# Another order for the first items of an attention loop, with shifts made by GpSimd and 36 idle transposes

**Profile.** One profiled execution on the slowest core, in us unless ns is written; L12 is line 12 of the kernel. 1 busy time (PEld: TensorE's weight loads), 2 busy tenths in 40 slices (PEclk: granted clock), 3 DMA queues, 4 the chain that ended last, 5 costly groups with the idle time before them and its releaser, 6 DMA issues.

```text
span 537.1 us, 11796 instructions
## 1 busy us (share of the span) xinstructions
PE 492.9 (92%) x4149; PEld 373.6 (70%) x4149; DVE 391.6 (73%) x1028; ACT 383.8 (71%) x748; POOL 249.6 (46%) x187
## 2 busy tenths in 40 slices
PE   6548989999999999999999999899899699999993
PEld 6326767777777777777777777795568576777763
DVE  4456657676766776776766776568878779999998
ACT  4568869898898898998998998735644644455561
POOL 3158656676676766676776776612710200000002
PEclk9569999999999999999999999998999989999998
DMA  7447899999979788896878999900000201111001
GB/s 201 102 89 172 146 234 226 207 241 227 193 180 161 156 170 163 129 197 152 170 171 156 167 209 184 201 1 1 2 1 1 79 1 40 41 41 39 1 2 39
DMA packets 225846, 65.73 MB, mean 122 GB/s; under 512 B 208656, under 2 KB 223360, under 8 KB 225792
## 3 DMA queue, kind: packets, MB, share of 16 engines
q1 hardware_dynamic: 223888, 64.37, 59.4%
q10 hardware_dynamic: 1904, 0.66, 0.5%
HBM read 12.58 MB, written 0.52 MB: 24 GB/s over the span
## 4 chain that ended last, share of the span: by engine, by line
PE 62%; DVE 10%; ACT 3%; issue 3%; POOL 2%; DMA 1%; DVEq 0%; ACTq 0%; POOLq 0%
PE ps L1195 16%; PE ps L1213 6%; PE ps L1215 6%; PE ps L1214 6%; PE ps L1125 3%; PE ps L1478 2%; PE ps L1480 2%; PE ps L1479 2%; PE ps L1463 2%; PE ps L1465 2%; PE ps L1464 2%; DMA ptT<-phl 1%; ACT probs L473 1%; PE ps L1279 1%; PE ps L1233 1%
## 5 line engine op out<-in xcount | busy, mean ns | idle before, releaser
L360 POOL TENSOR_TENSOR phl<-probs,phl 128x768 f16<-128x768 f32 x128 | 210.4, 1644 | 108.5 <-ACT phl L481 108.5
L774 DVE TENSOR_REDUCE neg_max<-ps 128x1 f32<-128x768 f32 x128 | 121.9, 952 | 41.3 <-PE ps L1195 41.0
L473 ACT ACTIVATE probs<-ps,neg_max 128x768 f32<-128x768 f32 x128 | 115.7, 904 | 6.7 <-DVE neg_max L774 1.9
L1195 PE MATMUL ps<-kv,qkh 128*128 128x512 f16 (+1 forms) x512 | 106.8, 332 | 12.8 <-ACT probs L473 9.6
L481 ACT CAST phl<-probs 128x768 f16<-128x768 f32 x128 | 106.5, 832 | 8.7 <-DMA ptT<-phl 5.0
L1213 PE MATMUL ps<-ptT,kv 128*128 128x256 f16 x384 | 104.7, 273 | 4.7 <-issue 1.9
L1215 PE MATMUL ps<-ptT,kv 128*128 128x256 f16 x384 | 104.7, 273 | 0.0
L1214 PE MATMUL ps<-ptT,kv 128*128 128x256 f16 x384 | 104.7, 273 | 0.0
L355 POOL TENSOR_TENSOR rstd<-var_e,minus_half 128x4 f32<-128x4 f32 (+2 forms) x14 | 14.4, 1029 | 158.0 <-DVE var_e L706 146.7
L1195 PEld LDWEIGHTS ps<-kv,qkh 128*128 128x128 f16 x512 | 47.3, 99 | 34.5 <-ACT qkh L467 8.2
L1195 PE MATMUL ps<-kv,qkl 128*128 128x512 f16 (+1 forms) x256 | 63.9, 332 | 0.0
(11 more groups left out here) (184 smaller groups left out, 942.7 us busy)
## 6 DMA issues: line engine op xcount, KB each, us to landing
ptT<-phl SPq DMA_TRANSPOSE x128, 3.5
w_in_sb<-in_L_ffn_w_in SPq DMA_DIRECT2D x8, 256.0 KB, 3.5
mid<-in_L_ffn_w_out SPq DMA_DIRECT2D x8, 256.0 KB, 3.1
w1n<-in_L_ffn_w SPq DMA_DIRECT2D x8, 256.0 KB, 2.7
w2n<-in_L_ffn_w SPq DMA_DIRECT2D x8, 256.0 KB, 2.9
w<-in_L_xattn_Wkv SPq DMA_DIRECT2D x1, 896.0 KB, 6.5
ctx_sb<-in_ctx SPq DMA_DIRECT2D x3, 256.0 KB, 6.6
w<-in_L_xattn_Wq SPq DMA_DIRECT2D x1, 448.0 KB, 3.3
```

The costliest lines, as they stand in the source:

```text
L360: pool.tensor_tensor(lo, probs[:, j, :], hi, ALU.subtract).then_inc(probs_low_ready, 1)
L473: nc.scalar.activation(probs[:, j, :], S_PS[j][:, 0:NK], ACT.Exp, bias=neg_max[:, j:j + 1], accum_out=den[:, 2 * (n % 8) + j, :]).then_inc ...
L774: nc.vector.tensor_reduce(neg_max[:, j:j + 1], S_PS[j][:, 0:NK], op=ALU.max, axis=AX.X, negate=True).then_inc(max_ready, 1)
L1195: last = mm(S_PS[j][:, lo:hi], w[:, n % 2, q], keys[:, b, lo:hi], start=start, stop=w is qkl, skip_group_check=True)
```

**Starting point.**

| what | us |
|---|---|
| median of 3 runs (lowest, highest) | 539.69 (538.38, 540.36) |
| the profiled execution: its own time, its span | 538.91, 537.1 |
| TensorE busy, share of the span | 492.9, 92% |
| VectorE, ScalarE, GpSimd busy | 391.6, 383.8, 249.6 |
| TensorE busy in 0 to 30 / 30 to 35 / 35 to 60 / 60 to 70 | 19.1 / 0.0 / 20.4 / 10.0 |
| granted TensorE clock in 15 to 20 / 25 to 30 / 30 to 35 / 35 to 40 / 45 to 50 (1.00 is full) | 0.50 / 1.00 / 0.65 / 0.50 / 1.00 |
| one maximum (L774), one exponential (L473), one cast of it (L481) | 0.95, 0.90, 0.83 |

**Computes.**

```python
x = layer_norm(x, ln_m_g, ln_m_b)            # x: ctx_1024, [4, 512, 128]
lat = layer_norm(latents, ln_l_g, ln_l_b)    # latents: layer-normed input, [4, 256, 128]
q = lat @ Wq                                 # 16 heads of 64
kv = jnp.concatenate([x, lat], axis=1) @ Wkv # 768 keys for each batch
dots = q @ k^T * scale;  attn = softmax(dots);  out = attn @ v
return out @ Wout
```

**Change tried.** The product that gives `shift` moves from VectorE to GpSimd, with the negated means made ahead by VectorE. The first keys are transposed in two parts around `pair_T(0)`. In items 0 to 2 the next query is copied after both halves of an item. Batch 3 is normalised in item 2 and its keys are made in items 3 and 4, in another PSUM bank (7). The second pair's weights are transposed in item 2 and multiplied in item 6 (before: 3 and 5). Keys go back by DMA in items 1, 3 and 5. TensorE makes 12 idle transposes behind `queries(0)` and behind the keys of items 0 and 1.

```diff
+FIRST_FILL = 12
-        KEYS_PS = (bank(5, 0, SQ), bank(4))
+        KEYS_PS = [(bank(5, 0, SQ), bank(4))] * (B - 1) + [(bank(7, 0, SQ), bank(7))]
-            return 3 if p == 1 else PAIR_ITEMS * (p - 1) + 1      # pair_T_item
+            return 2 if p == 1 else PAIR_ITEMS * (p - 1) + 1
-            return 5 if p == 1 else PAIR_ITEMS * (p - 1) + 4      # pair_AB_item
+            return 6 if p == 1 else PAIR_ITEMS * (p - 1) + 4
 SyncE, for n in range(ITEMS):
-                if n + 1 < B:
-                    keys_back(n + 1)
                 probs_T(n)
+                if n in (1, 3, 5):
+                    keys_back((n + 1) // 2)
 GpSimd:
             def keys_rstd(b, lo, hi, count):
...
+                rsqrt(rstd[:, m], var_e[:, m], key_rstd_ready)
+                pool.wait_ge(key_rstd_ready, count)
+                pool.tensor_tensor(shift[:, m], minus_mean[:, m], rstd[:, m], ALU.mult).then_inc(key_shift_ready, 1)
...
             for n in range(ITEMS):
+                if n == 1:
+                    keys_rstd(B - 1, 0, KT, B + 1)
                 probs_low(n, 0)
-                if n + 1 < B:
-                    keys_low(n + 1)
+                if n < 2:
+                    keys_low(n + 1, 0)
+                    keys_low(n + 1, 1)
+                if n in (3, 4):
+                    keys_low(B - 1, n - 3)
                 probs_low(n, 1)
-                if n == 0:
-                    keys_rstd(B - 1, 0, KT, 2 * B)
 ScalarE:
+            act.wait_ge(ln_loaded, 64)
+            keys_T(0, 0)
             pair_T(0)
-            act.wait_ge(ln_loaded, 64)
-            keys_T(0)
+            keys_T(0, 1)
...
             for n in range(ITEMS):
-                if n == 1:
+                if n == 2:
                     for k in range(2):
                         normalise_keys(B - 1, k, B + 1)
-                if n + 1 < ITEMS:
+                if LAG <= n < ITEMS - 1:
                     queries_high(n + 1)
                 exponentials(n, 0)
...
                 probs_high(n, 0)
-                if n in pairs_T:
+                if n < 2:
+                    keys_T(n + 1, 0)
+                    keys_T(n + 1, 1)
+                if n >= LAG and n in pairs_T:
                     pair_T(pairs_T[n])
+                if n in (3, 4):
+                    keys_T(B - 1, n - 3)
...
                 exponentials(n, 1)
-                if n + 1 < B:
-                    keys_T(n + 1)
                 probs_high(n, 1)
+                if n < LAG:
+                    queries_high(n + 1)
+                    if n in pairs_T:
+                        pair_T(pairs_T[n])
 VectorE:
+                step(nc.vector.tensor_scalar(minus_mean[:, part], mv[:, part, 0], -1.0, None, ALU.mult))
...
             key_stats(0, split=True)
-            key_shift(0, CT, KT, 1)
-            key_shift(0, 0, CT, 2)
             key_stats(1)
-            key_shift(1, 0, KT, 3)
-            keys_high(0, low=True)
+            keys_high(0, 0, low=True)
+            keys_high(0, 1, low=True)
             pair_AB_low(0)
+            queries_low(0)
             key_stats(2)
-            key_shift(2, 0, KT, 4)
-            queries_low(0)
             for n in range(ITEMS):
                 maximum(n, 0)
-                if n == 1:
-                    key_shift(B - 1, 0, KT, B + 1)
-                if n + 1 < ITEMS:
+                if LAG <= n < ITEMS - 1:
                     queries_low(n + 1)
...
                 maximum(n, 1)
-                if n + 1 < B:
-                    keys_high(n + 1)
+                if n < 2:
+                    keys_high(n + 1, 0)
+                    keys_high(n + 1, 1)
+                if n < LAG:
+                    queries_low(n + 1)
                 if n == 0:
                     key_stats(B - 1)
+                if n in (3, 4):
+                    keys_high(B - 1, n - 3)
 TensorE:
+            keys_T(0, 0)
             pair_T(0)
+            keys_T(0, 1)
             pair_AB(0, 0)
             pair_AB(0, 1)
-            keys_T(0)
             queries(0)
+            keep_clock(FIRST_FILL, 7)
             for n in range(ITEMS):
                 scores(n, 0)
                 if n < LAG:
                     scores(n, 1)
-                    if n != 1:
-                        queries(n + 1)
-                    keys_T(n + 1)
-                    if n == 1:
-                        queries(n + 1)
+                    queries(n + 1)
+                    if n < 2:
+                        keys_T(n + 1, 0)
+                        keys_T(n + 1, 1)
+                        keep_clock(FIRST_FILL, 7)
+                    if n in pairs_T:
+                        pe.wait_ge(pair_ab_low_ready, 1)
+                        pair_T(pairs_T[n])
                     continue
...
+                if n in (3, 4):
+                    keys_T(B - 1, n - 3)
                 scores(n, 1)
                 attend(n - LAG, 1)
```

More of the change, by code:

```diff
@@ L83, in transformer_program @@
         var_e = sb("var_e", [P, B * KT])
+        minus_mean = sb("minus_mean", [P, B * KT])
         shift = sb("shift", [P, B * KT])
@@ L363, in keys_rstd, with keys_low @@
                 pool.wait_ge(key_var_ready, count)
[L364 to L370, removed]
+                m = slice(b * KT + lo, b * KT + hi)
+                rsqrt(rstd[:, m], var_e[:, m], key_rstd_ready)
+                pool.wait_ge(key_rstd_ready, count)
+                pool.tensor_tensor(shift[:, m], minus_mean[:, m], rstd[:, m], ALU.mult).then_inc(key_shift_ready, 1)
+            def keys_low(b, k):
+                lo, hi = KEY_PARTS[k]
+                pool.wait_ge(keysT_high_ready, 2 * b + k + 1)
+                pool.tensor_tensor(ktl[:, b, lo:hi], early[:, b * NK + lo:b * NK + hi], kth[:, b, lo:hi],
+                                   ALU.subtract).then_inc(keysT_low_ready, 1)
             keys_rstd(0, CT, KT, 1)
             keys_rstd(0, 0, CT, 2)
-            keys_rstd(1, 0, KT, 4)
-            keys_rstd(2, 0, KT, 6)
+            keys_rstd(1, 0, KT, 3)
+            keys_rstd(2, 0, KT, 4)
             for n in range(ITEMS):
+                if n == 1:
+                    keys_rstd(B - 1, 0, KT, B + 1)
                 probs_low(n, 0)
-                if n + 1 < B:
-                    keys_low(n + 1)
+                if n < 2:
[3 more added lines that the diff above has]
+                    keys_low(B - 1, n - 3)
                 probs_low(n, 1)
-                if n == 0:
-                    keys_rstd(B - 1, 0, KT, 2 * B)
             def rsqrt_half(c, src_sem, count, dst_sem, dst=rstd, src=var_e):
@@ L444, in pair_AB, with keys_T @@
                 nc.scalar.copy(ab[:, p % 2, :, 0::2, :], AB_PS).then_inc(pair_ab_high_ready, 1)
[L446 to L452, removed]
+            def keys_T(b, k):
+                lo, hi = KEY_PARTS[k]
+                act.wait_ge(keysT_made, 2 * b + k + 1)
+                g = 2 - 2 * k
+                nc.scalar.activation(early[:, b * NK + lo:b * NK + hi], KEYS_PS[b][k], ACT.Identity,
+                                     bias=ln_cols[:, g + 1:g + 2], scale=ln_cols[:, g:g + 1]).then_inc(keysT_copied, 1)
             def normalise_keys(b, k, count):
@@ L715, in latents, with minus_means @@
                         stats_of(x_cur[:, QT * b + j, :], b * KT + CT + j)
+                def minus_means(part):
+                    step(nc.vector.tensor_scalar(minus_mean[:, part], mv[:, part, 0], -1.0, None, ALU.mult))
                 def latents_variance():
@@ L734, in key_stats @@
                     settle()
+                    minus_means(lat)
+                    settle()
                     latents_variance().then_inc(key_var_ready, 1)
@@ L737, in key_stats, with keys_high @@
                 settle()
-                aggregate(tok if split else slice(tok.start, lat.stop))
+                part = tok if split else slice(tok.start, lat.stop)
+                aggregate(part)
                 settle()
+                minus_means(part)
                 if not split:
-                    latents_variance().then_inc(key_var_ready, 1)
+                    step(latents_variance())
+                settle()
                 nc.vector.tensor_scalar(var_e[:, tok], mv[:, tok, 1], LN_EPS, None, ALU.add).then_inc(key_var_ready, 1)
[L744 to L758, removed]
+            def keys_high(b, k, low=False):
+                lo, hi = KEY_PARTS[k]
+                dve.wait_ge(keysT_copied, 2 * b + k + 1)
+                src = early[:, b * NK + lo:b * NK + hi]
+                nc.vector.tensor_copy(kth[:, b, lo:hi], src).then_inc(keysT_high_ready, 1)
+                if low:
+                    dve.wait_ge(keysT_high_ready, 2 * b + k + 1)
+                    nc.vector.tensor_tensor(ktl[:, b, lo:hi], src, kth[:, b, lo:hi], ALU.subtract).then_inc(keysT_low_ready, 1)
             def pair_AB_low(p):
@@ L1157, in pair_AB, with keys_T @@
                 mm(AB_PS[:, h, 1, :], wT[:, 2, :], wout_sb[r, p, :], start=True, stop=True).then_inc(pair_ab_made, 1)
```

(14 more changed lines are left out.)

**Predicted.** The start of TensorE's full work, nearly always busy from about 60 us, was taken to shift the end. 539.7 + 1.1 (item 3 later) + 0.7 (batch 3's keys) = 541.5; predicted 541.3 us, 538.2 to 544.3.

**Effect.** New time over old: 1.0060, so slower.

The changed kernel takes 541.49 us (median of 14 runs, 540.10 to 543.38); the kernel before, beside it, 538.53 us (14 runs, 536.93 to 540.36). The ratio is 1.0060, 95% interval 1.0046 to 1.0075: slower by 0.6%. The profiled execution of the changed kernel took 543.38 us with a span of 541.6 us, the highest of its runs, so its trace shows somewhat more loss than the median does.

The account below looks back on a forecast made before the run.

Parts of the forecast that it names:

- TensorE isn't the limit before 50 us: First 50 us: TensorE's largest wait, 8.0 us, is for item 1's probabilities; nearly always busy from about 60 us.
- Item 0 hardly moves: Item 0's first exponentials, 24.04 before, expected at 23.5 to 24.1; ScalarE must normalise batch 2 first, 2.5 us.
- Taking batch 3's normalising out of the gap between items 0 and 1: The 11.9 us between exponentials of items 0 and 1 lose batch 3's normalising; item 1 starts about 33.7, before 35.93.
- The serial query makes the next periods longer: Next query copied after both halves: items 1 to 2 take 8.1 to 8.9 us against 6.2, 2 to 3 6.9 against 5.65.
- item 3 begins 1.1 us later: Item 3's exponentials: 33.7 + 8.3 + 6.9 = 48.9, against 47.80 before, so 1.1 us later.
- Batch 3's keys in items 3 and 4 cost 0.7 us: Batch 3's transposes and copies partly meet a loaded TensorE and ScalarE in items 3 and 4: 0.7 us more.
- The idle transposes cost nothing and bring little clock: Idle transposes fall into waits and cost nothing; TensorE still stands idle some us after them, so little clock is expected.
- Sum 541.5: Whole kernel: 539.7 + 1.1 for item 3's later start + 0.7 for batch 3's keys = 541.5 us.
- less than 0.5% had been held likelier: Whole kernel's time against before: within 0.5% 0.50, slower by over 0.5% 0.32, faster by over 0.5% 0.18.

**Why the time came out near the forecast, though the loss was larger and two steps failed.**

The main cause of the 0.6% is the new order of the queries in items 0 to 2: ScalarE copies the next query only when both halves of an item are exponentiated and cast, so the next scores can't overlap them. With that order alone undone the changed kernel took 537.34 us instead of 541.49 (0.9986 of before, interval 0.9972 to 1.0001); with that order alone put into the kernel before, it took 543.56 us instead of 537.91 (1.0106, 1.0057 to 1.0154).

- *TensorE isn't the limit before 50 us, and the start of full work shifts the end.* Right. From item 9 to item 59 the profiled runs of before and after stay 3.50 us apart, within 0.02.
- *Item 0 hardly moves: its exponentials at 23.5 to 24.1, for 24.04.* They came at 23.06, a little earlier: right behind batch 2's normalising, where before ScalarE first stood 2.66 us for the next query.
- *Taking batch 3's normalising out of the gap between items 0 and 1 brings about 2 us.* The mechanism was right and the size too small: item 1's exponentials were expected at 33.7 and came at 31.72 (before 35.93).
- *The serial query makes the next periods longer: 8.1 to 8.9 us and 6.9 us, for 6.22 and 5.65.* Right in kind, and it is what the two single-part runs confirm. Measured: 7.75 and 7.56. In both ScalarE's own chain took about half a microsecond less than forecast (4.9 us instead of 5.5, 3.8 instead of 4.3). Item 2's scores ran at full clock, 1.2 us up to its first maximum, behind 12 idle transposes and 2.4 us of idle time; so the first period was shorter. Item 3's ran at half clock after 3.85 us idle and took 2.1 us where the 6.9 held 1.2; so the second was longer.
- *So item 3 begins 1.1 us later, near 48.9.* Wrong. It began at 47.03, 0.77 us earlier than before. Item 1's start had been put 2.0 us too late, and the two periods together came 0.1 us from their sum.
- *Batch 3's keys in items 3 and 4 cost 0.7 us, and nothing else is lost there.* Wrong. From the first exponential of item 3 to item 9 the changed kernel lost 4.3 us in the trace. What counts there isn't when ScalarE reaches item 3 but when TensorE has done its scores and starts the first product with the keys. Before, item 3's scores were finished during a wait for batch 3's copies, at full clock; in the changed kernel they start at 43.92 behind the serial query and are followed by that product at half clock. By that product's start the lead was gone (it starts 0.26 us later than before), and the 3.50 us at item 9 are these 0.26, 1.36 us of half clock, about 1.0 us of batch 3's transposes and of the wait for its copy, and some 0.8 us of longer waits in items 8 and 9.
- *The idle transposes cost nothing and bring little clock.* The first half is right: without them the kernel took 544.45 us (four runs, 540.45 to 546.72), not less. On the second the trace shows 0.9 us between items 1 and 2.
- *Sum 541.5, forecast 541.3; measured 541.49.* That the numbers meet is in part luck. The sum starts from 539.69 us, the median of three runs, but over 14 runs the kernel before took 538.53: a loss of 1.8 us was summed, 2.96 us were measured (0.6%, where less than 0.5% had been held likelier). And the two wrong steps pull against each other: in the trace item 3 began 1.9 us earlier than forecast, and 3.6 us more than forecast were lost behind it, by a trace whose loss is itself above the median's.

The rival reasons. Half clock as the main cause is not borne out by the medians: 30 more idle transposes before item 3 gave 540.65 for 541.49 us, and 18 of them on the kernel with the old query order gave 0.9992 beside 0.9986, though in both traces the first product did run at full clock and item 9 came 3.3 and 1.4 us sooner. With the old query order alone the first product with the keys ran at half clock too, and the kernel was 4.15 us faster all the same. The clock does go with the spread of the runs, in both kernels alike: the changed kernel's seven runs with a mean granted clock of 0.975 or more took 540.10 to 541.49 us, its seven with 0.970 or less 541.46 to 543.38 (medians 540.97 and 542.56), and of 19 runs of the kernel before the nine with 0.972 or more have a median of 537.79, the seven with 0.968 or less 539.30. At either clock the changed kernel is about 3.2 us slower. The granted clock also rises at different points in runs of the same instructions: in the changed kernel's trace the first four score products of item 0 took 1.49 us, in that of the kernel with 30 more idle transposes, which come only later, 1.01. The Trainium skill, page "TensorE: Matmul & The Clock Gate", section "Part 1: The HAM clock gate (the "warmup" mystery)", says that the throttled state is the default and that the point at which it ends varies from run to run of one kernel. These two traces agree with the second of these. Batch 3's keys as the main cause are not borne out either: made in item 2 instead, the kernel took 542.77 us (1.0074, 1.0043 to 1.0105). That run puts them into a longer serial chain, so what they cost in items 3 and 4 (about 1.0 us in the trace) isn't tested by itself.

Open: how much of the loss is due to the clock in item 3 (0.8 us by the medians, with intervals that overlap; 3.3 by a pair of traces, one of a longest and one of a fastest run), and whether the rest of the change, about 1.2 us faster by the medians with an interval that just reaches no change, is a gain.

**What to carry to other kernels.**

In a loop whose stages run on several engines, look where the small step that releases the next item's first stage stands in its engine's order. Here copying a 0.4 us query behind two exponentials and two casts, instead of ahead of them, cost 4 to 6 us over three items, more than the 3.2 us that emptying the largest gap gave. Compare losses, too, and not only times: a forecast that starts from the median of three runs can meet the measured time and miss the loss by more than 1 us. Judge a reordered ramp by when the limiting engine starts work that it can't catch up (here TensorE's scores and first product of item 3), not by the first instruction of each item. And when single traces and medians disagree, the medians decide: the profile shown for the changed kernel was its longest run, and one fix looked worth 3.3 us by its trace and 0.8 by its runs.

**What the runs showed of the hardware.**

The granted clock fell to half after TensorE had stood idle for 3.85 us (item 3's scores, 1.44 us for four products of 512 columns) and was full after 2.4 us behind a group of idle transposes (0.81 us for the same four). In the trace with 30 more idle transposes in item 2, 2.9 us behind the same earlier group, item 2's scores began at full (0.81) and went to half (1.48 for four in its second half). In the kernel with the old query order, idle for 2.61 us before item 3, the scores began at full and went to half within the same group (0.77 us for two products where 0.49 is full), so the length of the idle time alone doesn't tell the clock. GpSimd's product for six shifts took 0.20 us (0.29 once) and its power of the same six columns 1.32 us, so the product adds little to a chain that already passes through GpSimd.
